# Retention stage: the projections run one unit ahead of the loops in place of two

## The edit

One unit is projected in the head (unit 0). The loop of unit u holds the projections of unit u + 1, so the loops of units 0, 1 and 2 have projections beside them. The transposes of units 2 and 3 move out of the head, behind the second item of the loops of units 0 and 1, and take a turn in the two banks that the loops share. A wait of the first `o` for all transposes is gone, since their banks no longer lie where `o` writes.

```diff
-AHEAD = 2
+AHEAD = 1
...
     for u in range(AHEAD):
         for part, rest in zip(inputs(u), more if u == 0 else [[]] * 4):
             ev += [e for e in part if e != ("qbd", 0)] + rest
-        ev.append(("xt", u + 2))
     ev.append(("biases",))
...
                 if u + AHEAD < UNITS:
                     ev += inputs(u + AHEAD)[i]
                 ev.append(("o", u, i))
+                if i == 1 and u + AHEAD < UNITS - 1:
+                    ev.append(("xt", u + AHEAD + 1))
                 if ITEMS[i][0] == TPU // 2 - 1:
                     ev.append(("evac", u, ITEMS[i][1]))
...
-            elif e[0] in ("kt", "u", "var", "proj", "next_xt"):
+            elif e[0] in ("kt", "u", "var", "proj", "xt", "next_xt"):
                 later.append(e)
...
                     if pair == 0 and u > 0:
                         pe.wait_ge(o_ready, HG * (u - 1) + hg + 1)
-                    if n == 0:
-                        pe.wait_ge(ln.xt_ready, UNITS)
                     pe.wait_ge(kv_ready, u + 1)
```

## What the kernel has to compute

```
h = layernorm(x)
q, k, v = split(h @ w_qkv + b_qkv)          # 128, 128, 256 wide
q = xpos(q); k = xpos(k, downscale)         # rotation: x*cos + rotate_every_two(x)*sin
r = einsum('bhid,bhjd->bhij', q, k) * dk**-0.5 * decay_mask      # 8 heads
out = einsum('bhij,bhjv->bhiv', r, v)
normed = (out - mean) / sqrt(var + eps)     # by head
x = x + (silu(h @ w_g + b_g) * normed) @ w_p + b_p
```

## Baseline

| | |
|---|---|
| median of 3 runs | 465.74 us |
| profiled execution, its own time | 461.56 us |
| its span, first to last instruction | 459.5 us |
| TensorE matmul (PE) busy | 400.4 us, 87% |
| VectorE (DVE) busy | 282.3 us, 61% |
| ScalarE (ACT) busy | 247.5 us, 54% |
| GpSimd (POOL) busy | 112.1 us, 24% |
| mean granted TensorE clock | 0.980 of full speed |

### Profiler output for the unedited kernel

How to read it: one execution, slowest core, us unless ns; L and a number is a source line. 1 busy time by engine, 2 the same in 40 slices (tenths; PEclk the granted TensorE clock), 3 DMA queues, 4 the chain that set the end, 5 groups by cost and what they waited for, 6 DMA issues and landing times. The chain is left out here.

```text
span 459.5 us, 9242 instructions
## 1 busy us (share of the span) xinstructions
PE 400.4 (87%) x3422; PEld 235.4 (51%) x3422; DVE 282.3 (61%) x699; ACT 247.5 (54%) x495; POOL 112.1 (24%) x152
## 2 busy tenths in 40 slices
PE   5788787999989999999689989979899999879991
PEld 4575454556555656556353733355455556653330
DVE  7757654557727485564344638678556486763866
ACT  6344454557556566646367766676522522316665
POOL 8381506716070240601010000004732122200000
PEclk9999999899999999999799999999999999999996
DMA  7797874556965678468221040000000000003003
GB/s 223 211 211 178 234 202 124 146 138 190 232 186 121 159 225 247 137 141 248 95 73 53 0 93 1 1 0 2 0 1 0 1 2 1 2 0 92 1 0 92
DMA packets 38044, 46.68 MB, mean 102 GB/s; under 512 B 4976, under 2 KB 28912, under 8 KB 37424
## 3 DMA queue, kind: packets, MB, share of 16 engines
q1 hardware_dynamic: 37136, 45.31, 36.7%
q10 hardware_dynamic: 864, 0.79, 0.6%
HBM read 25.93 MB, written 18.58 MB: 97 GB/s over the span
## 5 line engine op out<-in xcount | busy, mean ns | idle before, releaser
L794 ACT ACTIVATE a_probs<-a_st 128x512 f32<-128x512 f32 x192 | 106.8, 604 | 63.5 <-PE a_st L843 36.6
L689 DVE TENSOR_REDUCE a_mx<-a_work 128x2 f32<-128x512 f32 x128 | 83.7, 686 | 36.1 <-PE a_work L929 35.9
L929 PE MATMUL a_work<-a_kst,a_qbd 128*128 128x256 f32 x256 | 61.6, 326 | 2.8 <-DMA a_qbd<-scratch_parts 0.9
L843 PE MATMUL a_st<-a_qbd,a_kst 128*128 128x512 f32 x128 | 52.2, 426 | 10.9 <-DMA a_qbd<-a_mrow 7.0
L610 POOL TENSOR_SCALAR w_rest<-const,a_own_head 128x256 f32<-128x256 f32 x56 | 50.8, 927 | 42.1 <-PE a_work L826 21.2
L929 PEld LDWEIGHTS a_work<-a_kst,a_qbd 128*128 128x128 f32 x256 | 43.1, 195 | 32.9 <-DVE a_mx L689 21.0
L863 PE MATMUL a_pv<-a_probs,a_vx 128*32 128x256 f32 x512 | 42.0, 401 | 0.1
L620 POOL TENSOR_TENSOR a_o_nrm<-a_o_val,a_o_rec 128x512 f32<-128x512 f32 x7 | 9.0, 1281 | 118.8 <-DMA a_o_rec<-scratch_r 51.8
L843 PEld LDWEIGHTS a_st<-a_qbd,a_kst 128*128 128x128 f32 x128 | 24.1, 195 | 16.3 <-DMA a_qbd<-a_mrow 8.6
L1601 DVE TENSOR_TENSOR r_masked<-r_s,const 128x1024 f32<-128x1024 f32 x16 | 19.4, 1215 | 18.6 <-PE r_s L1735 18.6
L847 PE MATMUL a_st<-a_qbd,a_kst 128*128 128x512 f32 x64 | 27.6, 467 | 1.4 <-DMA a_qbd<-a_mrow 1.0
(11 more groups left out here) (211 smaller groups left out, 729.7 us busy)
## 6 DMA issues: line engine op xcount, KB each, us to landing
a_kst<-scratch_parts SPq DMA_DIRECT2D x16, 512.0 KB, 4.6
a_qbd<-scratch_parts SPq DMA_DIRECT2D x32, 128.0 KB, 4.4
a_qbd<-scratch_parts SPq DMA_DIRECT2D x32, 120.0 KB, 5.8
scratch_o<-a_o_raw SPq DMA_DIRECT2D x7, 512.0 KB, 2.8
scratch_parts<-a_khi SPq DMA_DIRECT2D x12, 256.0 KB, 3.2
scratch_parts<-a_qhi SPq DMA_DIRECT2D x12, 256.0 KB, 4.1
f_xp<-ln_xt SPq DMA_DIRECT2D x4, 512.0 KB, 5.5
a_o_rec<-scratch_r SPq DMA_DIRECT2D x7, 256.0 KB, 3.5
```

Of the source, the lines that this page charges most:

```text
L689: nc.vector.tensor_reduce(mx[:, AJ * qt + j:AJ * qt + j + 2, g], bank[:, :].rearrange("p (h k) -> p h k", h=2), AX_X, ALU.max).then_inc(ma ...
L794: nc.scalar.activation(probs[n % 4][:, 512 * half:512 * (half + 1)], st[m % 3][:, :], ACT.Exp, scale=A_SCALE).then_inc(probs_ready, 1)
L843: ins = pe.matmul(out[:, :].rearrange("p (j q) -> p j q", j=2), k[:, g, at:at + P], pairs, start=True, stop=True)
L929: ins = pe.matmul(bank[:, HT * i:HT * (i + 1)], q[:, g, j + i, at:at + P], k[:, g, HT * b:HT * (b + 1)], start=True, stop=True)
```

## Measured

New time over old: 1.0292, so slower.

The changed kernel takes 478.71 us (median of 4 runs, 476.09 to 481.66) beside 465.32 us of the kernel before on the same chip: 1.0292 times as long, 95% interval 1.0218 to 1.0366, about 13.4 us slower. The forecast direction was right, the time lies above the forecast range.

The account below looks back on a forecast made before the run. TensorE was taken to bound the loops, and ScalarE's qbd the first score. Head -2.9, unit 2's loop +7.1 and transposes +0.9 gave +5.1 us, +8.3 with the clock's fall (chance 0.85): 473.6 us, range 469.8 to 476.5.

Parts of the forecast that it names:

- VectorE was said to have room in the loop of unit 2: Loops: TensorE is the bound, and VectorE and ScalarE have room for the work that moves; no size of its own.
- The head: Head: first score, no longer behind unit 1's gate, waits for ScalarE's qbd until about 324.8 us; 2.9 us saved.
- The loop of unit 2: Loop of unit 2: projections come back, 6.6 us, plus about 0.5 us for the next block's transposes; +7.1 us.
- The clock: Start of first loop: TensorE's idle time in the head drops its clock to 1.2 GHz; +3.2 us, chance 0.85.
- The transposes: First two loops: the two moved transposes add about 0.5 us each, 0.9 us together.
- The sum: Whole kernel: +5.1 us without the clock's fall, +8.3 us with it; 473.6 us predicted, slower 0.94.

## Looking back

### Why the kernel became slower than the forecast said

The main cause of the 13.4 us is that unit 1's projections lay in a wait of the head. TensorE has to wait for ScalarE's qbd of unit 0 there in any case, 5.32 us in the changed kernel. With one unit ahead the projections leave the wait, and the first score comes only 2.95 us earlier; the work of the last unit comes back in the loop of unit 2, which grows by 7.99 us; and TensorE stands idle in the head until its clock falls, which costs the first loop 5.1 us. Two steps of the forecast failed: the clock's fall was put at 3.2 us, and VectorE was said to have room in the loop of unit 2.

**The head.** The forecast was that the first score comes only 2.9 us earlier, since qbd holds it. It came 2.95 us earlier, and TensorE's timeline puts its last wait, 5.32 us, down to qbd. With about 4.6 us of useless matmuls put into that wait, the first score started 13.97 us behind the first projection, and 13.94 us without them. This step was right.

**The loop of unit 2.** The forecast was +7.1 us: unit 2's loop would look like unit 1's, 22.20 us against 15.60, plus 0.5 us for a set of transposes. It became 23.59 us, +7.99 us. Most of this step was right: with unit 3's projections in it TensorE is busy 21.70 us in this loop, where it was busy 14.05 us before, so the loop could not stay near 15.60 us. The reason given, that TensorE binds and that VectorE and ScalarE have room, was wrong for VectorE. In this loop VectorE also has the next block's norm, which unit 1's loop lacks. Its timeline in the changed kernel:

```profile
388.77 1.74 DVE L1610 RECIPROCAL r_rec<-r_sd 128x256 f32<-128x256 f32 x1
390.50 0.18 DVE L146 RECIPROCAL ln_rstd<-ln_std 128x4 f32<-128x4 f32 x1
390.71 1.11 DVE L148 TENSOR_SCALAR ln_xn<-x_res,ln_mv,ln_rstd 128x128 f32<-128x128 f32 x4
391.75 1.21 DVE L1602 TENSOR_TENSOR r_masked<-r_s,const 128x1024 f32<-128x1024 f32 x1
392.88 1.27 DVE L1587 TENSOR_TENSOR r_val<-r_work,values 128x512 f32<-128x512 f32 x2
```

TensorE makes the projections of the values; its spread of the reciprocals, soon after, needs the bank from which the values are evicted:

```profile
390.12 1.99 PE L1702 MATMUL r_work<-values,ln_xt 128*128 128x256 f32 x8
...
394.25 1.14 PE L1785 MATMUL r_work<-r_rec,const 64*128 64x256 f32 x8 [1.01 <-DVE r_val L1587]
```

The eviction runs behind reciprocal, norm and mask, without a break between them, and the spread waits 1.01 us for it. In the loop of unit 1 of the same trace, without the norm, the spread does not wait; no run takes the norm out, so its part is argued from these timelines. The Trainium skill ("TensorE: Matmul & The Clock Gate", section "Architectural detail: the array is 16× 32×32, not 1× 128×128") says that VectorE's queue is strictly first in, first out; the trace agrees here, as the values' projections end at 392.11 us and their eviction starts at 392.88 us, behind norm and mask.

With VectorE's evictions of unit 3 cut to an eighth the loop was 22.65 us, so 0.94 us of the 7.99 are VectorE's. With TensorE's projections of unit 3 cut to an eighth it was 24.10 us, no shorter: VectorE's queue then held the spread (a wait of 3.03 us), and the clock fell behind it. With both cut the spread came 3.1 us earlier, where either cut alone had brought 0.9. So this loop is held by both engines, which arrive at the spread within about 1 us of each other, and taking one engine's share away shows little of what the other holds. How long the loop would be with both cut and the clock at 1.00 was not measured.

**The clock.** The forecast gave a fall of the clock behind the idle time a chance of 0.85 and 3.2 us, half of a stretch of 6.70 us at 0.52 that followed an idle time of 3.3 us in attention. The mechanism was right and the size was off. Behind 5.3 us of idleness the first loop ran for 10.35 us at 0.50, the 1.2 GHz level, with TensorE busy all the time. With the idle time filled by useless matmuls the first loop fell from 23.21 to 18.08 us at a clock of 1.00, in two kernels: the fall costs 5.1 us. In five traces with the idle time left unfilled, this one among them, the half clock lasted 10.0 to 10.35 us of the first loop. The Trainium skill ("TensorE: Matmul & The Clock Gate", section "Part 1: The HAM clock gate (the "warmup" mystery)") holds that the low clock is the default and activity lifts it; the trace agrees, as the clock stayed at 1.00 with the wait filled and without that came back only behind 10.35 us of matmuls.

**The transposes.** The forecast was 0.9 us in the first two loops. They cost 0.58 and 0.59 us, 1.2 us together, and putting them back into the head gave back as much (0.94 and 0.60 us in the loops, less 0.31 us in the head).

**The sum.** Forecast: -2.9 + 7.1 + 0.9 + 3.2 = +8.3 us. Measured in retention: -2.95 + 7.99 + 1.2 + 5.1 = +11.3 us. The two mis-sized terms, the clock (+1.9) and the wait for VectorE in unit 2's loop (+0.9), carry nearly all of the gap between these sums. The forecast time of 473.6 us holds the fall of the clock at 0.85 of its 3.2 us, which adds 0.5 us to the gap. Another 1.7 us of the traces' difference, which the forecast did not have, lies in the feed-forward block behind retention, where the first matmuls ran at 0.54 in the changed kernel and at 1.00 before. Whether the change causes this stays open. With TensorE's projections of unit 3 cut, the same block ran at 1.00 behind the same 13.98 us of retention and took 46.64 us; in the other five variants of the changed kernel its first 3.4 us ran at 0.51 to 0.64 and it took 48.3 us. Of the kernel before only one trace exists.

### What to carry to other kernels

Work that fills a wait for another engine cost nothing here where it stood, and took its whole price where it was moved to (7.99 us more in the loop); so before a prologue is shortened, look at what its last wait is, and whether the loop that takes the work is already full on more than one engine. An idle stretch of TensorE can have a second price in the clock of the dense stretch behind it, and here it exceeded what the shorter prologue saved (5.1 us against 2.95). When one engine's load in a loop is cut and the loop does not shrink, that does not clear the engine: look for a second engine that arrives at the same point.

### What was not expected of the hardware

The time at half clock behind an idle stretch was not the same in two places: 6.70 us behind 3.3 us idle in attention before, with TensorE busy 6.13 us of it, and 10.35 us behind 5.3 us in the changed kernel, with TensorE busy all the time. Two places show no relation between the two lengths. The clock also fell without a long gap. With both of unit 3's shares cut, TensorE was busy 1.13 us between 384.50 and 387.60 us, in one piece between waits of 1.16 and 0.88 us, and from 388 us on the clock was at 0.51:

```profile
384.50:387.60 3.10, 1.13 (x8) 0.76 (x8) 1.82 (x5) 0.62 (x1) 0.00 (x0) 1.00 0.00 0
```

```profile
385.63 1.13 PE L1789 MATMUL r_work<-r_rec,const 64*128 64x256 f32 x8 [1.16 <-DVE r_val L1589]
387.64 0.45 PE L1710 MATMUL r_work<-ln_xt,w_rest 128*128 128x64 f32 x2 [0.88 <-DVE r_gated L1619]
```

In the changed kernel itself the same step of 1.14 us stands between waits of 1.01 and 0.88 us, and the clock stayed at 1.00 through that loop. What decides between the two was not found.
